# Queries of the second attention projected already turned, their rotary halves swapped by on-chip transfers

**Profile.** One profiled execution on the slowest core, in us unless ns is written; L12 is line 12 of the kernel. 1 busy time (PEld: TensorE's weight loads), 2 busy tenths in 40 slices (PEclk: granted clock), 3 DMA queues, 4 the chain that ended last, 5 costly groups with the idle time before them and its releaser, 6 DMA issues. The chain is left out here.

```text
span 1293.1 us, 22847 instructions
## 1 busy us (share of the span) xinstructions
PE 1168.6 (90%) x8094; PEld 1026.8 (79%) x8094; DVE 919.8 (71%) x2550; ACT 738.7 (57%) x1825; POOL 526.3 (41%) x722
## 2 busy tenths in 40 slices
PE   3789588999699999879999999998996999999998
PEld 2666357888478778779999999998995788888887
DVE  7889756754567787688888988888895544544544
ACT  2588343333288888666776777776665333333332
POOL 0566141122165445454566566566443122122221
PEclk9899779999799999989999999999998999999999
DMA  7000111221110000123114213122111323333221
GB/s 299 2 1 2 31 53 47 82 82 42 48 41 2 1 1 2 38 44 101 38 38 140 49 39 106 43 58 50 38 38 42 108 104 115 115 115 113 98 104 61
DMA packets 32064, 81.69 MB, mean 63 GB/s; under 512 B 5448, under 2 KB 9160, under 8 KB 30672
## 3 DMA queue, kind: packets, MB, share of 16 engines
q1 hardware_dynamic: 31952, 80.24, 20.3%
HBM read 60.13 MB, written 1.21 MB: 47 GB/s over the span
## 5 line engine op out<-in xcount | busy, mean ns | idle before, releaser
L1052 POOL TENSOR_TENSOR f_w_lo<-f_stage,f_w_hi 128x768 fp32r<-128x768 f32 x49 | 90.7, 1854 | 327.2 <-ACT f_w_hi L1078 327.2
L1598 POOL TENSOR_TENSOR ga_prob<-ga_prob,ga_rinv 128x128 f32<-128x128 f32 (+1 forms) x256 | 120.3, 506 | 111.7 <-DVE ga_rinv L1740 111.7
L1116 ACT ACTIVATE f_act_hi<-bank 128x512 fp32r<-128x512 f32 x98 | 58.6, 598 | 173.5 <-DVE bank L1216 173.5
L84 PE MATMUL bank<-f_h_hi,f_w_hi 128*128 128x512 f32 x392 | 155.8, 397 | 0.0
L86 PE MATMUL bank<-f_h_hi,f_w_lo 128*128 128x512 f32 x392 | 155.8, 397 | 0.0
L85 PE MATMUL bank<-f_h_lo,f_w_hi 128*128 128x512 f32 x392 | 154.9, 395 | 0.0
L1212 DVE TENSOR_TENSOR f_silu_weighted<-bank,f_wb 128x512 f32<-128x512 f32 x96 | 66.3, 691 | 117.9 <-ACT bank L1108 115.9
L1661 ACT ACTIVATE ga_prob<-ga_prob,ga_nmax 128x128 f32<-128x128 f32 (+1 forms) x256 | 113.4, 444 | 20.8 <-DVE ga_nmax L91 20.8
L1605 POOL TENSOR_TENSOR ga_swap<-ga_swap,ga_sin 128x512 f32<-128x512 f32 (+1 forms) x80 | 96.4, 1216 | 49.9 <-DMA ga_swap<-ga_raw 49.1
L84 PE MATMUL bank<-f_w_hi,f_act_hi 128*128 128x256 f32 x392 | 110.8, 283 | 4.8 <-DVE f_act_lo L1218 4.8
L1218 DVE TENSOR_TENSOR f_act_lo<-bank,f_act_hi 128x512 fp32r<-128x512 f32 x98 | 67.8, 692 | 65.1 <-ACT f_act_hi L1116 65.1
(11 more groups left out here) (337 smaller groups left out, 3866.2 us busy)
## 6 DMA issues: line engine op xcount, KB each, us to landing
f_wb<-f_w_rows SPq DMA_DIRECT2D x40, 512.0 KB, 4.0
f_stage<-in_f_weights SPq DMA_DIRECT2D x49, 384.0 KB, 3.1
ga_swap<-ga_raw SPq DMA_DIRECT2D x128, 128.0 KB, 2.3
ga_stage_wo<-in_ga_wo SPq DMA_DIRECT2D x4, 1024.0 KB, 7.7
ga_stage_w<-in_ga_w SPq DMA_DIRECT2D x2, 1408.0 KB, 6.0
ga_stage_w<-in_ga_w SPq DMA_DIRECT2D x2, 1152.0 KB, 5.9
la_wo<-in_la_wo SPq DMA_DIRECT2D x1, 2048.0 KB, 15.2
ga_swap<-ga_raw SPq DMA_DIRECT2D x32, 64.0 KB, 2.0
```

What stands on the lines that cost most here:

```text
L84: pe.matmul(out, ah, bh, start=start, stop=False, skip_group_check=True)
L1052: pool.tensor_tensor(w_lo[j][:], stage[j][:], w_hi[j][:].bitcast(F32), ALU.subtract).then_inc(s_lo, 1)
L1116: act.activation(act_hi[c][:], UP[c][:], ACT.Copy).then_inc(s_ahi, 1)
L1598: pool.tensor_tensor(prob[:, h, cols], prob[:, h, cols], rinv[:, h, t:t + 1].broadcast_to([P, cols.stop - cols.start]), ALU.mult).then_inc ...
```

**Old kernel.**

| | us |
|---|---|
| median of 3 runs | 1299.08 |
| lowest, highest run | 1293.42, 1303.06 |
| profiled execution, its own time | 1295.14 |
| its span in the profile | 1293.1 |
| first to last turn of queries (start) | 354.0 to 522.3 |

**Task.**

```python
kv_c = kv @ W_kvc
q_c = q @ W_dq
q_nope = (q_c @ W_uq).reshape(b, lq, H, HD).transpose(0, 2, 1, 3)
q_rope = (q_c @ W_qr).reshape(b, lq, H, R).transpose(0, 2, 1, 3)
...
q_rope = _rope(q_rope, lq)   # x1*cos - x2*sin, x1*sin + x2*cos on halves x1, x2
k_rope = _rope(k_rope, lk)
scores = (einsum('bhqd,bkhd->bhqk', q_nope, k_nope) + einsum('bhqr,bkr->bhqk', q_rope, k_rope)) * scale
scores = where(good[:, None, :, :], scores, NEG)
attn = softmax(scores, axis=-1)
out = einsum('bhqk,bkhd->bqhd', attn, v).reshape(b, lq, H * HD)
return out @ W_o
```

**Modification.** The projection takes the weights as the stationary operand and the latent queries of the batch as the moving one, two heads at a time (a pair), so that its result in bank 0 or 1 has the query's columns on the partitions and needs no turn. The rotary rows (partitions 64 to 127) are copied by ScalarE to `raw`; two on-chip DMA transfers on SyncE's queue write them to `swap` with their halves exchanged; GpSimd multiplies all 128 partitions of `swap` by the sines (64 rows of it are zero), VectorE multiplies the rotary rows by the cosines in PSUM and adds `swap` in PSUM. Two tables with the columns on the partitions are loaded for that. Units are ordered by head pairs (two token tiles each), each engine's list is reordered as the diff shows, and the loads for the third attention are issued from ScalarE.

```diff
@@ -1965,6 +1968,11 @@
...
+
+            @block.sync
+            def _(sp):
+                for tile, name in ((cosT, "la_cosT"), (sinT, "la_sinT")):
+                    sp.dma_start(tile[:], env.dram[name]).then_inc(s_tables, 16)
...
@@ -2020,54 +2028,64 @@
...
-        q = sb("q", [P, 2, HG, FW])
-        rot_a, rot_b = sb("rot_a", [P, 2, HG, RD]), sb("rot_b", [P, 2, HG, RD])
-        qT_hi, qT_lo = sb("qT_hi", [P, 2, HG, P], F32R), sb("qT_lo", [P, 2, HG, P], F32R)
+        raw, swap = sb("raw", [P, 2, 2, S]), sb("swap", [P, 2, 2, S])
+        qT_hi, qT_lo = sb("qT_hi", [P, 2, 2, S], F32R), sb("qT_lo", [P, 2, 2, S], F32R)
...
+        rope = slice(KVC, KVC + RD)
...
 
         TURNED = (bank[6], bank[7], bank[3], bank[2])
         Y = bank[2]
         pT_bank = lambda u: TURNED[u][:].rearrange("p (k j n) -> p k j n", k=2, j=2)
-        heads = lambda tile: tile[:].rearrange("p (h n) -> p h n", h=HG)
+        pair = lambda p: bank[p][:].rearrange("p (h n) -> p h n", h=2)
+        table = lambda v: v[rope, :].unsqueeze(1).broadcast_to([RD, 2, S])
...
         def pT_view(u):
 
-            h, p = u // 2, u % 2
-            return pT[:, :, 2 * p:2 * p + 2, h * P:(h + 1) * P]
+            p, t = u // 2, u % 2
+            return pT[:, :, 2 * p:2 * p + 2, tokens(t)]
...
         @block.sync
         def _(sp):
-            ahead.sync_load(sp)
+            half = RD // 2
+            for n in range(B * NG):
+                for p in range(2):
+                    sp.wait_ge(s_raw, 2 * n + p + 1)
+                    first, second = slice(KVC, KVC + half), slice(KVC + half, KVC + RD)
+                    sp.dma_start(swap[first, p], raw[second, p]).then_inc(s_sw[p], 16)
+                    sp.dma_start(swap[second, p], raw[first, p]).then_inc(s_sw[p], 16)
             grouped.sync(sp)
 
         @block.gpsimd
         def _(pool):
-            def rope_sum(n, t):
+            def sines(n, p):
                 if n < B * NG:
-                    pool.wait_ge(s_rot, 6 * n + 3 * t + 3)
-                    pool.tensor_tensor(q[:, t, :, KVC:], rot_a[:, t], rot_b[:, t], ALU.add).then_inc(s_roped, 1)
+                    pool.wait_ge(s_sw[p], 32 * n + 32)
+                    pool.tensor_tensor(swap[:, p], swap[:, p], sinT[:].unsqueeze(1).broadcast_to([P, 2, S]),
+                                       ALU.mult).then_inc(s_sin, 1)
...
-            for t in range(2):
-                rope_sum(0, t)
+            pool.wait_ge(s_tables, 32)
+            pool.wait_ge(s_zero, 1)
+            for p in range(2):
+                sines(0, p)
             for n in range(0, B * NG):
                 for u in range(2):
                     normalise(n, u)
-                rope_sum(n + 1, 0)
+                sines(n + 1, 0)
...
-                rope_sum(n + 1, 1)
+                sines(n + 1, 1)
...
             def q_copy(n, t):
                 if n < B * NG:
                     act.wait_ge(s_q, 2 * n + t + 1)
-                    act.activation(q[:, t], bank[t][:].rearrange("p (h f) -> p h f", h=HG), ACT.Copy).then_inc(s_qc, 1)
+                    wait_from_one(act, s_roped, 2 * (n - 1) + t + 1)
+                    act.activation(raw[rope, t], pair(t)[rope], ACT.Copy).then_inc(s_raw, 1)
                 else:
                     (grouped.values_high if t else grouped.swapped)(act, t)
 
-            def q_high(n):
-                for t in range(2):
-                    act.wait_ge(s_qT, 2 * n + t + 1)
-                    act.activation(qT_hi[:, t], heads(bank[t]), ACT.Copy).then_inc(s_qTh, 1)
+            def q_high(n, p):
+                if n < B * NG:
+                    act.wait_ge(s_roped, 2 * n + p + 1)
+                    act.activation(qT_hi[:, p], pair(p), ACT.Copy).then_inc(s_qTh, 1)
...
             def softmaxed(n):
                 b = ahead.batch(n, NG + 3)
-                exps(n, (0, 1))
+                exps(n, (0,))
                 q_copy(n + 1, 0)
+                exps(n, (1,))
+                q_copy(n + 1, 1)
                 if b is not None:
                     ahead.scalar_hi(act, b, Y)
                 exps(n, (2,))
                 if n:
                     outputs_high(n - 1)
-                q_copy(n + 1, 1)
                 exps(n, (3,))
-                pT_copy(n, (0, 1))
+                pT_copy(n, (0,))
+                q_high(n + 1, 0)
+                pT_copy(n, (1,))
+                q_high(n + 1, 1)
...
             def begin(first):
                 q_copy(0, 0)
                 q_copy(0, 1)
-                q_high(0)
+                ahead.sync_load(act)
+                q_high(0, 0)
+                q_high(0, 1)
...
             def step(cur, nxt, edge, renew):
-                q_high(nxt.n)
...
         @block.vector
         def _(dve):
-            def rotate(n, tiles=(0, 1)):
-                for t in tiles:
-                    if n == B * NG:
-                        (grouped.values_low if t else grouped.cosine)(dve, t)
-                        continue
-                    dve.wait_ge(s_qc, 2 * n + t + 1)
-                    cs = lambda v, lo, w: v[:, t, lo:lo + w].unsqueeze(1).broadcast_to([P, HG, w])
-                    q_bank = bank[t][:].rearrange("p (h f) -> p h f", h=HG)
-                    dve.tensor_tensor(rot_a[:, t], q_bank[:, :, KVC:], cs(key_cos, 0, RD), ALU.mult).then_inc(s_rot, 1)
-                    dve.tensor_tensor(rot_b[:, t, :, 0:half], q_bank[:, :, KVC + half:], cs(key_sin, 0, half),
-                                      ALU.mult).then_inc(s_rot, 1)
-                    dve.tensor_tensor(rot_b[:, t, :, half:], q_bank[:, :, KVC:KVC + half], cs(key_sin, half, half),
-                                      ALU.mult).then_inc(s_rot, 1)
-
-            def q_low(n):
-                for t in range(2):
-                    dve.wait_ge(s_qTh, 2 * n + t + 1)
-                    dve.tensor_tensor(qT_lo[:, t], heads(bank[t]), qT_hi[:, t].bitcast(F32),
-                                      ALU.subtract).then_inc(s_qTl, 1)
+            def cosine(n, p):
+                if n == B * NG:
+                    (grouped.values_low if p else grouped.cosine)(dve, p)
+                    return
+                dve.wait_ge(s_raw, 2 * n + p + 1)
+                dve.tensor_tensor(pair(p)[rope], pair(p)[rope], table(cosT), ALU.mult).then_inc(s_cos, 1)
+
+            def roped_sum(n, p):
+                if n < B * NG:
+                    dve.wait_ge(s_cos, 2 * n + p + 1)
+                    dve.wait_ge(s_sin, 2 * n + p + 1)
+                    dve.tensor_tensor(pair(p)[rope], pair(p)[rope], swap[rope, p], ALU.add).then_inc(s_roped, 1)
+
+            def q_low(n, p):
+                if n < B * NG:
+                    dve.wait_ge(s_qTh, 2 * n + p + 1)
+                    dve.tensor_tensor(qT_lo[:, p], pair(p), qT_hi[:, p].bitcast(F32), ALU.subtract).then_inc(s_qTl, 1)
...
-            def maxima(n, b):
-                for u in range(4):
+            def maxima(n, b, units):
+                for u in units:
                     dve.wait_ge(s_s, 4 * n + u + 1)
                     for j in range(2):
-                        masked_negmax(dve, prob[:, u, j, :], bank[4 + u][:, j * S:(j + 1) * S], bias[:, 2 * b + u // 2, :],
+                        masked_negmax(dve, prob[:, u, j, :], bank[4 + u][:, j * S:(j + 1) * S], bias[:, 2 * b + u % 2, :],
                                       nmax[:, u, j:j + 1]).then_inc(s_max, 1)
                     if u >= 2:
                         inverse(n, u - 2)
@@ -2191,15 +2213,17 @@
                 dve.tensor_tensor(rows2, Y[:].rearrange("p (t d) -> p t d", t=2), rows2, ALU.add).then_inc(s_add, 1)
 
             def softmaxed(n):
-                maxima(n, n // NG)
-                rotate(n + 1, (0,))
+                maxima(n, n // NG, (0, 1))
+                cosine(n + 1, 0)
+                maxima(n, n // NG, (2, 3))
+                cosine(n + 1, 1)
                 b = ahead.batch(n, NG + 3)
                 if b is not None:
                     ahead.vector_lo(dve, b, Y)
                 inverse(n, 2)
                 if n:
                     outputs_low(n - 1)
-                rotate(n + 1, (1,))
+                roped_sum(n + 1, 0)
                 inverse(n, 3)
                 b = ahead.batch(n, NG + 1)
                 if b is not None:
...
+                q_low(n + 1, 0)
+                roped_sum(n + 1, 1)
                 if n:
                     residual(n - 1, (n - 1) // NG)
+                q_low(n + 1, 1)
 
             def begin(first):
-                rotate(0)
-                q_low(0)
+                dve.memset(swap[0:KVC], 0.0).then_inc(s_zero, 1)
+                dve.wait_ge(s_tables, 32)
+                for p in range(2):
+                    cosine(0, p)
+                for p in range(2):
+                    roped_sum(0, p)
+                for p in range(2):
+                    q_low(0, p)
                 softmaxed(0)
 
             def step(cur, nxt, edge, renew):
-                q_low(nxt.n)
```

(76 more changed lines are left out.)

**Forecast.** The prediction took GpSimd's row, then the second rotary sum, residual and last turn, as the limit: 1.4 us in each of 15 steps plus 1 us for the first swap, +22, taken as +20, gave 1319 us (1302 to 1333).

**After the run.** Run time went up by 4.6%.

| | before | with the change |
|---|---|---|
| median us (runs) | 1297.94 (4) | 1357.28 (4) |
| lowest, highest | 1293.42, 1303.06 | 1356.02, 1360.62 |
| profiled execution, its span | 1295.14, 1293.1 | 1358.11, 1356.3 |

The ratio is 1.0458 with a 95% interval of 1.0427 to 1.0488: the change makes the kernel 59 us slower.

The account below looks back on a forecast made before the run.

Parts of the forecast that it names:

- TensorE's gain of 0.87 us a group does not come, as the removed turns had filled waits: Second attention, TensorE: dropping the query turns saves 14 us in all only if TensorE stays the limit, which was not expected.
- GpSimd's row becomes the chain, and the second rotary sum, the residual and the last turn follow it: 12.1 us a group: Second attention group: GpSimd's row ends at about 10.3 us; sum, residual and turn add about 0.7, 0.7 and 0.4.
- 1.4 us more in each of 15 steps: Second attention, group to group: 12.1 us against 10.73, some 1.4 us more in each of 15 steps.
- those groups were longer already and gain less: Groups with third-attention work: may already be longer and so lengthen less; the total was taken as +20 instead of +22 us.
- the first swap in the open costs 1 us: Start of the second attention: the first swap's transfers are not hidden and add 1 us; later ones hide.

**Why the prediction was wrong.**

**The direction and the chain of a plain group were right, the size was not.** Predicted were 1319 us (1302 to 1333), measured 1357.3 against 1297.9 before: 59 us slower where about 20 were forecast.

**The main cause.** In the steady groups the last turn of probabilities needs PSUM bank 2, which is free only when VectorE has added the output product to x (the residual). In VectorE's in-order list that residual now stands behind the second rotary sum of the next group, and the sum waits for GpSimd's second sine product. TensorE paused 2.1 us there in a plain group at full clock and 3.5 to 4.5 us in the groups with work for the third attention. Moving the residual ahead of the sum, with all work kept, gave 1337.9 us, 19 of the 59 us back. Filling the pause with unused matmuls, all waits kept, gave 1346.2 us: so 11 us of the loss are the granted clock that the pause lowers; the two figures overlap. With the residual moved, leaving out half of GpSimd's sine products and half of VectorE's rotary work gave 18 us more (1320.3). 22 us then remain.

**Step: TensorE's gain of 0.87 us a group does not come, as the removed turns had filled waits.** Right. The turns are gone, and pauses of 1.4 to 4.5 us stand in their place.

**Step: GpSimd's row becomes the chain, and the second rotary sum, the residual and the last turn follow it: 12.1 us a group.** Right for a plain group, and 0.4 us short. Counted from the first score product, normalising began at 4.9 us (forecast 4.6), the second sine product ended at 10.4 (10.3), and the group took 12.47 us at full clock. GpSimd's fourth normalising is not in that chain: taken ahead of the second sine product, it made the kernel slower (1371.8 us), since the sine product and all behind it came later and the wait for the residual grew to 2.8 us. Only with the residual out of the way does the turn wait for the fourth normalising, at 11.86 us a group. There, leaving out half of the sine products gave 9 us (1329.2), half of VectorE's rotary work 4 (1334.0), both together 18 (1320.3).

**Step: 1.4 us more in each of 15 steps.** This is the term that failed: it was 3.2 us (187.8 to 235.8 us behind the first scores). The prediction priced one plain group at full clock, 10.73 to 12.1, and took it for all. Two things were left out. The clock: behind a pause of 2 us the next 16 or so matmuls of 256 columns often started 0.21 us apart instead of 0.12 (1.2 instead of 2.4 GHz), which puts their delay ahead of the maxima and makes 12.47 us 13.84. And the groups with work for the third attention.

**Step: those groups were longer already and gain less.** Wrong in sign. VectorE's statistics and normalising stand ahead of the residual too. Before, they lengthened a group by 0.9 and 1.2 us, to 11.58 and 11.89. With the change two such groups took 16.39 and 16.82 us, 4.8 and 4.9 more, at granted clocks of 0.79 and 0.80. Part of that is the clock: a statistics group at 1.00 took 14.11, which is 2.5 more than before, and with the pause filled a normalising group at 1.00 took 15.02, 3.1 more. A plain group at 1.00 lost 1.7.

**Step: the first swap in the open costs 1 us.** It cost 8: the stage up to the first scores took 15.2 us instead of 7.1. With the transfers left out it took 7.0, and the kernel 1350.8 us instead of 1357.3. Three of the first four transfers took 6.7 to 7.5 us beside the loads for the third attention, where the median was 2.0; that the loads are the reason is read from the trace, not tried. In the steady groups the transfers were hidden, as predicted: without them the groups kept their period.

**What stays open.** With the residual first and both halvings the kernel is still 22 us above the one before. In the profiled executions 6 us are the start, 12 lie behind the first scores and 4 outside the second attention. The order at the end of VectorE's list in a group (residual, two splits and a sum ahead of the next maxima) explains the 12 by the trace only, and nothing here explains the 4.

**What to carry to other kernels.**

When a change takes work off the busiest engine, look at each wait that this work had covered, and follow the buffer behind it to the instruction that frees it: if that stands in an in-order list behind something that waits for a third engine, the wait is paid in every round. Price the rounds that carry extra work apart, since work that was partly hidden comes out in the same pause. And allow for a pause of 2 us on TensorE to cost twice, by itself and by the slower matmuls behind it; here that came in about half of the groups.

**What the runs showed of the hardware.**

- Fourteen unread matmuls in a pause of 2.1 us made the kernel 11 us faster: the same group took 12.47 us at a granted clock of 1.00 instead of 13.84 at 0.88. Not each such pause lowered the clock: without the filler, one group with a pause of 2.10 us and the next, with one of 3.76 us, both ran at 1.00.
- A product or sum of 512 columns on 64 partitions, in PSUM, took VectorE 0.71 us, no less than the residual on 128 (0.69); half the columns took 0.44.
- GpSimd's product of two full float32 operands took 1.28 us for 512 columns and 0.73 for 256; with one factor per row, repeated along it (normalising), 512 columns took 1.04. The first two give (1.28 - 0.73) / 256 = 2.1 ns a column. The Trainium skill, "GPSIMD Engine Reference", section "Elementwise — side-by-side cycle accounting", has about 2.6 cycles of 1.2 GHz an element for two inputs; an estimate from that page is 2.2 ns, and the trace agrees.
